# Query parts earlier, and the hidden layer turned by DMA, in an attention and feed-forward kernel

## The edit

In the narrow path `q_low(i + 1)` moves from behind `latent_out` to behind `rope_low` on VectorE. In the feed-forward stage the rounding becomes two ScalarE passes, the second writing bf16 to a new buffer `hq16`, and two DMA transposes a tile replace `turn_h` and `hT_out`. The roundings move into the next tile's silus; the output product is cut into halves of 8 matmuls, one between the pairs of `gate_val`; `finish` and `scale_o` move behind the second chunk on VectorE, and `split_sx` ahead of `scatter_y` on GpSimd. The narrow path becomes the first block of the branch, and the feed-forward code stands in both blocks; TensorE's loop there runs one tile a turn instead of two.

```diff
+            def phase2():                                    # sync
+                ...
+                def turn_h(t, n):
+                    sp.wait_ge(S["hq_ready"], 2 * t + n + 1)
+                    wait(sp, S["down_half"], 2 * t - 1 + n)
+                    sp.dma_start_transpose(hqT[:, 8 * n:8 * n + 8, :], hq16[:, 1024 * n:1024 * n + 1024]).then_inc(S[f"hqT_ready{n}"], 16)
+                for t in range(T):
+                    for n in range(2):
+                        turn_h(t, n)
...
-            with sp.If(spread > 0):                          # the same on every engine
+            with sp.If(spread < 1):
+                phase1(1)
+                phase2()
+            with sp.Else():
                 phase1(WMAX)
-            with sp.Else():
-                phase1(1)
+                phase2()
...
-            def turn_h(t, par):                              # tensor
-                ...
-            def down(t):
-                ...
+            def down(t, n):
+                if n == 0:
+                    wait(pe, S["y_ready"], t)
+                pe.wait_ge(S[f"hqT_ready{n}"], 16 * (t + 1))
+                for k in range(8 * n, 8 * n + 8):
                     mm = nc.tensor.matmul(ps_o[:, :], hqT[:, k, :], tern_o[:, k, :], start=(k == 0), stop=(k == FK - 1))
+                mm.then_inc(S["down_half"], 1)
-            def ffn(t, par, first=False, last=False):
-                if not first:
+            def ffn(t, behind=2, last=False):
+                if behind:
                     gate_val(t, 0)
-                    turn_h(t - 1, 1 - par)
+                if behind == 2:
+                    down(t - 2, 1)
                 gate_val(t, 1)
                 if not last:
                     turn_xq(t + 1)
-                if not first:
-                    down(t - 1)
+                if behind:
+                    down(t - 1, 0)
...
-            def hT_out(t, b):                                # scalar
-                ...
             def hq_out(t, par, n):
                 act.wait_ge(S["sh_done"], t + 1)
                 half = h_sb[par][:, n * 1024:(n + 1) * 1024]
-                nc.scalar.activation(half, half, ACT.Identity, scale=sh, bias=magic[:, 2:3]).then_inc(S["hq_ready"], 1)
+                nc.scalar.activation(half, half, ACT.Identity, scale=sh, bias=magic[:, 0:1]).then_inc(S["h_round"], 1)
+                act.wait_ge(S["h_round"], 2 * t + n + 1)
+                wait(act, S[f"hqT_ready{n}"], 16 * t)
+                nc.scalar.activation(hq16[:, n * 1024:(n + 1) * 1024], half, ACT.Identity, bias=magic[:, 1:2]).then_inc(S["hq_ready"], 1)
             def ffn(t, par, first=False, last=False):
                 if not first:
+                    hq_out(t - 1, 1 - par, 0)
                     silu(t, 0)
                 silu(t, 1)
                 if not first:
-                    hT_out(t - 1, 0)
-                    hT_out(t - 1, 1)
+                    hq_out(t - 1, 1 - par, 1)
                 silu(t, 2)
                 silu(t, 3)
                 if not last:
                     xqT_out(t + 1)
-                hq_out(t, par, 0)
-                hq_out(t, par, 1)
...
                             rope_low(i, g + 1)               # vector, attention
+                            if g == 2 and not last:
+                                q_low(i + 1)
...
-                        if u % W == 0 and g == 2 and not last:
+                        if u % W == 0 and g == 2 and not last and W > 1:
                             q_low(i + 1)
...
             def ffn(t, par, ended=2, turn=True, norms=True): # vector
-                if ended == 2:
-                    finish(t - 2)
-                if ended:
-                    scale_o(t - 1)
                 if turn:
                     quant_x(t + 1)
                 chunk(t, par, 0)
...
                 max_h(t, par, 1)
+                if ended == 2:
+                    finish(t - 2)
+                if ended:
+                    scale_o(t - 1)
                 if norms:
                     stats(t + 2, S["bn2"], S["aggr2"], S["veps2"])
                 chunk(t, par, 2)
```

More of the change, by code:

```diff
@@ L88, in build @@
         vo_banks = (ps_s[0], ps_s[1], ps_pt, ps_out)
-        ps_g, ps_v, ps_tr = (ps_qa, ps_s[0]), (ps_qb, ps_s[1]), (ps_pt, ps_ol)
+        ps_g, ps_v = (ps_qa, ps_s[0]), (ps_qb, ps_s[1])
         ps_o, ps_xt = bank[6:8]
@@ L157, in build @@
         h_sb = [vof[:, 2048 * n:2048 * n + 2048] for n in range(2)]
-        h_low = [h.bitcast(F16).rearrange("p (n two) -> p n two", two=2)[:, :, 0] for h in h_sb]
         s_sb = [vof[:, 4096 + 512 * n:4608 + 512 * n] for n in range(2)]
         hqT = vof[:, 5120:6144].bitcast(BF16).rearrange("p (k n) -> p k n", k=FK)
+        hq16 = vof[:, 6144:7168].bitcast(BF16)
         stf = stage[:, :, :].rearrange("p m c -> p (m c)")
@@ L280, in build @@
             s_ready h_ready mh_part mh_done dh_done sh_done op_last
-            hq_ready tr_done hqT_ready o_done so_ready xb_ready y_ready""".split()
+            h_round hq_ready hqT_ready0 hqT_ready1 down_half so_ready xb_ready y_ready""".split()
         S = {n: sem(n) for n in names}
@@ L350, in phase1 @@
                 tile(T - 1)
+            def phase2():
+                sp.wait_ge(S["ql_done"], T * NG)
+                sp.wait_ge(S["qr_done"], T * NG)
+                sp.dma_start(ob_sb, out_b.partition_broadcast(P)).then_inc(S["bias_ld"], 16)
+                def turn_h(t, n):
[5 more added lines that the diff above has]
+                        turn_h(t, n)
             sp.wait_ge(S["uqk_ps"], NG)
@@ L354, in _ @@
             spread = sp.value_load(flag_i[0:1, 0:1], min_val=0, max_val=4 * T)
-            with sp.If(spread > 0):
+            with sp.If(spread < 1):
+                phase1(1)
+                phase2()
+            with sp.Else():
                 phase1(WMAX)
-            with sp.Else():
-                phase1(1)
-            sp.wait_ge(S["ql_done"], T * NG)
-            sp.wait_ge(S["qr_done"], T * NG)
-            sp.dma_start(ob_sb, out_b.partition_broadcast(P)).then_inc(S["bias_ld"], 16)
+                phase2()
         @block.tensor
@@ L631, in gate_val @@
                         mm.then_inc(S[done], 1)
-            def turn_h(t, par):
[L634 to L640, removed]
-            def down(t):
[L643 to L646, removed]
+            def down(t, n):
[3 more added lines that the diff above has]
+                for k in range(8 * n, 8 * n + 8):
                     mm = nc.tensor.matmul(ps_o[:, :], hqT[:, k, :], tern_o[:, k, :], start=(k == 0), stop=(k == FK - 1))
-                mm.then_inc(S["o_done"], 1)
-            def ffn(t, par, first=False, last=False):
-                if not first:
+                mm.then_inc(S["down_half"], 1)
+            def ffn(t, behind=2, last=False):
+                if behind:
                     gate_val(t, 0)
-                    turn_h(t - 1, 1 - par)
+                if behind == 2:
+                    down(t - 2, 1)
                 gate_val(t, 1)
@@ L656, in ffn, with phase2 @@
                     turn_xq(t + 1)
-                if not first:
-                    down(t - 1)
+                if behind:
+                    down(t - 1, 0)
+            def phase2():
+                pe.wait_ge(S["out_added"], T)
+                ffn(0, behind=0)
+                ffn(1, behind=1)
+                with pe.Fori(2, T - 1) as t:
+                    ffn(t)
+                ffn(T - 1, last=True)
+                down(T - 2, 1)
+                down(T - 1, 0)
+                down(T - 1, 1)
             pe.wait_ge(S["flag_ready"], 1)
             spread = pe.value_load(flag_i[0:1, 0:1], min_val=0, max_val=4 * T)
-            with pe.If(spread > 0):
+            with pe.If(spread < 1):
+                phase1(1)
+                phase2()
+            with pe.Else():
                 phase1(WMAX)
[L664 to L676, removed]
+                phase2()
         @block.scalar
@@ L892, in silu @@
                 nc.scalar.activation(s_sb[c % 2], ps_g[c % 2][:, :], ACT.Silu, scale=sgv[:, 0:1]).then_inc(S["s_ready"], 1)
-            def hT_out(t, b):
[L895 to L898, removed]
             def hq_out(t, par, n):
@@ L916, in ffn, with phase2 @@
                     xqT_out(t + 1)
-                hq_out(t, par, 0)
-                hq_out(t, par, 1)
+            def phase2():
+                ffn(0, 0, first=True)
+                ffn(1, 1)
+                with act.Fori(1, T // 2 - 1) as i:
+                    ffn(2 * i, 0)
+                    ffn(2 * i + 1, 1)
+                ffn(T - 2, 0)
+                ffn(T - 1, 1, last=True)
+                hq_out(T - 1, 1, 0)
+                hq_out(T - 1, 1, 1)
             act.wait_ge(S["flag_ready"], 1)
             spread = act.value_load(flag_i[0:1, 0:1], min_val=0, max_val=4 * T)
-            with act.If(spread > 0):
+            with act.If(spread < 1):
+                phase1(1)
+                phase2()
```

(47 more changed lines are left out.)

## The computation

```python
def attention(q, kv, seg_id, ...):              # q = layernorm(x)
    kv_c, q_c = kv @ W_kvc, q @ W_dq            # 128 and 192 wide
    q_nope, q_rope = q_c @ W_uq, rope(q_c @ W_qr)
    k_nope, v, k_rope = kv_c @ W_uk, kv_c @ W_uv, rope(kv_c @ W_kr)
    scores = (q_nope . k_nope + q_rope . k_rope) * scale
    good = (k_ids <= seg_id) & (k_ids >= seg_id - 8)
    attn = softmax(where(good, scores, -1e30))
    return (attn @ v) @ W_o

def bit_linear(x, w, b):                        # x rounded to 8 bits by row, w to -1, 0, 1
    ...
def ffn(x, ...):
    gate = silu(bit_linear(x, gate_w, gate_b))
    val = bit_linear(x, val_w, val_b)
    return bit_linear(gate * val, out_w, out_b)

x = x + attention(layernorm(x), ...)
x = x + ffn(layernorm(x), ...)
```

## The kernel as it stood

| what | value |
| --- | --- |
| time, median of 3 runs | 782.66 us (782.63 to 782.8) |
| the profiled execution: its own time, its span | 782.4 us, 780.6 us |
| busy over the span | TensorE 89%, VectorE 75%, ScalarE 63%, GpSimd 44% |
| 200 to 300 us (attention), 100 us long: TensorE, VectorE, ScalarE, GpSimd busy | 95.07, 82.22, 63.99, 54.41 us |
| 640 to 680 us (feed-forward), 40 us long: the same | 39.34, 31.36, 25.49, 12.73 us |
| granted TensorE clock in both stretches | 1.00 |
| DMA transpose of the probabilities (128x1024, 16 bits), issue to landing | 3.1 us |

### Profiler output for the unedited kernel

One profiled execution on the slowest core, in us unless ns is written; L12 is line 12 of the kernel. 1 busy time (PEld: TensorE's weight loads), 2 busy tenths in 40 slices (PEclk: granted clock), 3 DMA queues, 4 the chain that ended last, 5 costly groups with the idle time before them and its releaser, 6 DMA issues.

```text
span 780.6 us, 17967 instructions
## 1 busy us (share of the span) xinstructions
PE 697.1 (89%) x6033; PEld 431.0 (55%) x6058; DVE 589.1 (75%) x1373; ACT 492.4 (63%) x1147; POOL 344.0 (44%) x570
## 2 busy tenths in 40 slices
PE   3865969999999999899999999998879999999994
PEld 1343466676666666566666666666334444444442
DVE  6667777887888887788887888887377777777752
ACT  0655556666576566487787787786546666656562
POOL 2054045565565466365465456454222323333331
PEclk9985899999999999999999999999999999999998
DMA  9976014424324414414414424433200000000000
GB/s 306 356 247 186 3 35 112 104 70 127 109 47 128 121 34 128 122 35 128 122 34 128 121 47 121 115 66 96 49 1 14 28 13 27 27 13 27 13 28 27
DMA packets 89428, 68.54 MB, mean 88 GB/s; under 512 B 71728, under 2 KB 74928, under 8 KB 89264
## 3 DMA queue, kind: packets, MB, share of 16 engines
q1 hardware_dynamic: 86064, 57.63, 26.7%
q0 software_dynamic: 3328, 10.49, 4.5%
HBM read 47.08 MB, written 4.19 MB: 66 GB/s over the span
## 4 chain that ended last, share of the span: by engine, by line
PE 30%; issue 21%; POOL 19%; ACT 13%; DVE 12%; SPq 2%; DMA 1%; POOLq 1%; ACTq 0%; DVEq 0%; another core or an unknown queue 0%
PE bank L629 14%; PE bank L647 7%; POOL tA L1005 5%; POOL pr_all L1036 5%; POOL qrt L1008 4%; ACT pr_all L830 3%; ACT win L799 2%; POOL cs_sb L979 2%; DVE win L1414 2%; PE bank L461 2%; DVE tB L1407 2%; PE bank L638 2%; DVE x_all L1550 1%; DMA vo<-in_ctxT 1%; PE bank L624 1%
## 5 line engine op out<-in xcount | busy, mean ns | idle before, releaser
L552 PE MATMUL bank<-vo,win 128*128 128x512 f16 x768 | 176.2, 379 | 4.0 <-DVE win L1414 4.0
L830 ACT ACTIVATE pr_all<-bank,nm,factors 128x96 f32<-128x96 f32 x256 | 106.9, 427 | 103.4 <-DVE nm L1443 103.4
L552 PEld LDWEIGHTS bank<-vo,win 128*128 128x128 f16 x768 | 73.0, 98 | 80.9 <-DVE win L1414 5.2
L1005 POOL TENSOR_TENSOR tA<-tA,tB 128x256 f32<-128x256 f32 x64 | 49.9, 780 | 153.6 <-DVE tB L1407 153.6
L629 PE MATMUL bank<-tern,xnT 128*128 128x512 bf16 x495 | 113.6, 380 | 1.7 <-issue 1.1
L1414 DVE TENSOR_TENSOR win<-bank,win 128x512 f16<-128x512 f32 x64 | 44.3, 692 | 69.9 <-ACT win L799 69.9
L629 PEld LDWEIGHTS bank<-tern,xnT 128*128 128x128 bf16 x512 | 47.5, 98 | 60.1 <-issue 7.3
L1040 POOL TENSOR_TENSOR psplit<-pr_all,psplit 128x384 f16<-128x384 f32 x64 | 58.5, 914 | 48.8 <-ACT psplit L805 48.8
L1585 DVE SCALAR_TENSOR_TENSOR vo<-bank,small,vo 128x512 f32<-128x512 f32 x64 | 47.9, 750 | 39.4 <-PE bank L629 34.4
L500 PE MATMUL bank<-qcs,projw 128*128 128x128 f16 x768 | 75.3, 220 | 0.0
L892 ACT ACTIVATE vo<-bank,small 128x512 f32<-128x512 f32 x64 | 43.8, 685 | 41.3 <-PE bank L629 41.2
(11 more groups left out here) (239 smaller groups left out, 1631.3 us busy)
## 6 DMA issues: line engine op xcount, KB each, us to landing
stage<-in_gate SPq DMA_DIRECT2D x16, 512.0 KB, 4.1
stage<-in_val SPq DMA_DIRECT2D x16, 512.0 KB, 4.8
stage<-in_outw SPq DMA_DIRECT2D x16, 512.0 KB, 5.7
vo<-in_ctxT SPq DMA_DIRECT2D x4, 1024.0 KB, 10.6
tern<-in_wo SPq DMA_DIRECT2D x1, 4096.0 KB, 24.6
stage<-in_uqT SPq DMA_DIRECT2D x1, 1536.0 KB, 14.6
x_all<-in_itok SPq DMA_DIRECT2D x1, 1024.0 KB, 5.2
pt_sb<-psplit SPq DMA_TRANSPOSE x64, 3.1
```

The lines of the kernel that those rows point to most:

```text
L552: mm = nc.tensor.matmul(ps_out[:, :], ol[u % 2][:, q, j, :], vo[:, h, w, :], start=(h + w + q == 0), stop=(h == H - 1 and w == 1))
L830: ins = nc.scalar.activation(pr[u % 2][:, j * KW:(j + 1) * KW], ps_s[u % 2][:, j * KW:(j + 1) * KW], ACT.Exp, scale=sexp, bias=nm[u % 2][: ...
L1005: nc.gpsimd.tensor_tensor(tA[:, :, :], tA[:, :, :], tB[:, :, :], ALU.add).then_inc(S["rope_sum"], 1)
```

## Timing with the edit

The kernel now needs 2.9% less time.

| what | before | after |
| --- | --- | --- |
| time, median of 4 runs each | 782.64 us (781.62 to 782.8) | 759.92 us (758.05 to 761.87) |
| ratio, 95% interval | | 0.9713 (0.9678 to 0.9747) |
| span of the profiled execution | 780.6 us | 760.0 us |

What follows compares the result with a forecast made beforehand. TensorE was taken to bound both phases, 95% busy in attention and 98% in feed-forward. 782.7 - 9 (attention) - 10 (feed-forward) + 3 (end) = 766 us, range 755 to 776.

Steps and rivals of the forecast that it cites:

- Attention: Attention stretch: TensorE's 13.3 us of waits for the second low-query subtraction, 0.95 us in each of 14 tiles, should go; 9 us saved.
- a third comes back: Attention: the next group's scores, which hang on VectorE and GpSimd, will take back a third of the removed wait.
- Feed-forward: Feed-forward tiles: 16 transposes of 1.06 us leave TensorE for the DMA; 11.8 us expected a tile, 10 us saved in 14.
- The loop: Feed-forward tile: roundings, silus, products, maxima, finish and statistics through ScalarE and VectorE sum to about 11.7 us, above TensorE's 11.4.
- the 11.4: Feed-forward tile: what TensorE alone would need, about 11.4 us, once the 16 transposes leave it.
- The end: Last tile: two-pass rounding and a 3.1 us transpose replace two evictions before the last half product; about 3 us lost.
- The series: Last tile: rounding in two passes, then a 3.1 us transpose, one after the other before the last half product.
- The place of the branches I count as nothing: Branch between narrow and wide path: where its blocks stand was given no effect, 0 us in the sum.

## Afterwards

### Why the prediction was right in its sum, and where its steps missed

The forecast was 766 us in a range of 755 to 776, faster; the kernel takes 759.92 us where it took 782.64. The main cause is that TensorE, busy 95.07 of 100 us in attention and 39.34 of 40 in the feed-forward stage, lost a wait in the one and work in the other: with the queries' low part moved alone the kernel won 10.0 us (ratio 0.9872), with the feed-forward part alone 6.8 (0.9913). A third part, forecast as nothing, gave 3.9 us (0.9950).

- *Attention: 13.3 us of waits go, a third comes back, 9 us saved.* The mechanism was right. The two short subtractions run in VectorE's idle time, the projection waits no more, and attention shrank from 473.9 to 463.6 us, to 463.4 with this move alone. What comes back was also seen: the scores' wait for VectorE's low rope part rose from 4.3 to 11.5 us. These waits do not subtract to the 10.3 us won, since other waits shrank too.

- *Feed-forward: 16 transposes of 1.06 us leave TensorE, which would then need 11.4 us a tile, but a loop of roundings, silus, products and maxima holds the tile at 11.8 us; 0.75 a tile, 10 us.* The tile came out at 11.60 us in place of 12.57, and 12.1 us were won in the profiled execution (1.7 more in one where the first tiles kept the full clock). The loop was the mis-sized term. It exists, as VectorE's products now wait 11.1 us for silu between 600 and 720 us, but it does not bind: TensorE shows no wait there, and 16 idle transposes put back on it (0.89 us from the first to the matmul behind them) gave 0.80 us a tile back and 11.4 us over the stage. Nor is the 0.2 us above 11.4 the loop's. From start to start the transposes had taken 1.16 us (12.57 less this is the 11.4; less the 1.06 named beside it, it is 11.5), and the output product, cut in two, takes 3.74 us where it took 3.55: 12.57 - 1.16 + 0.19 = 11.60, all of it TensorE's own work.

- *The end: two rounding passes and a transpose of 3.1 us in series, 3 us lost.* The end lost 6.4 us, 13.6 to 20.0. From the first rounding to the first of the last matmuls it is 7.8 us where it was 3.4. The series was seen rightly, but the transpose that TensorE waited for took 5.24 us to land, not 3.1. It ran together with a second one and with the scatter of an output tile; that they slowed each other is likely, but was not tried. And TensorE's clock was left out: TensorE had nothing to do for 7.0 us, the granted clock fell to 0.50, the 1.2 GHz level, for the first nine of the last 16 matmuls, and the 16 took 5.50 us in place of 3.61. With 30 idle matmuls to keep TensorE busy until then, they took 3.62 us and the clock stayed at 1.00.

- *"The place of the branches I count as nothing."* This is the step that failed. Before, TensorE stood idle for 6.59 us at the branch to the second block, with no engine as releaser; with the narrow path first, that is 0.60 us, and with this edit alone the kernel won 3.9 us. Why the entry costs so much is argued, not shown: the list of DMA queues points at instruction fetches, 6 packets of one queue around the branch before, 2 after, and 2 with this edit alone. The Trainium skill, "Runtime: NRT & Kernel Launch", section "Instruction fetch mechanics", says that a taken branch to a target outside the fetched window waits for a DMA fetch of that page; the 6.59 us and the packets agree. The 6.59 us stood in the trace before the change, among the idle times that end with "issue". The other half of that change, the feed-forward code in both blocks, was counted rightly: with that code once behind the branch the kernel took 0.9685 of before, no more than with it twice (0.9713), although the engines then pass over the wide block.

So the forecast lay 6 us too high. The profiled execution was 20.6 us shorter where 16 had been forecast: three wins were larger (attention by 1, feed-forward by 2, the branch by 5 us) and the loss at the end was 4 us larger; the errors partly cancelled, and that part of the agreement is luck. The 5 us of the branch are what this pair of executions shows up to the first query projection: 6.0 us less idle time and 0.4 less behind it, against a stretch ahead of the branch that took 1.2 us longer after. The median of the runs, 759.92, is 2 us below that execution's 761.87.

### What to carry to other kernels

When a share of busy time near 98% suggests that one engine bounds a stage, move work off that engine and test it by putting idle work back: 0.89 us put back per tile lengthened the tile by 0.80. Read the idle times that end with "issue" as carefully as those that end with an engine, above all at a branch: put the path that runs in the first block. And price the end of a pipeline by itself: a transfer that is hidden in every tile stands bare in the last one, and here TensorE came back from that wait at half its clock.

### What the runs showed of the hardware

- Entering the second block of a branch cost TensorE 6.07 to 6.59 us of idle time in the three kernels that run the narrow path there, and 0.6 in the five where it is the first block. Going past the unused wide block later, behind the narrow path, shows no cost up to the next bias product: 474.4 us of attention, where 473.9 and 474.3 stood with nothing to pass over. Why this is so much cheaper was not tried; TensorE waits there for VectorE's last sum in any case. With the feed-forward code in both blocks the part behind the last `finish` took 9.2 to 9.4 us in three kernels, and 8.6 in the five with it once.
- A DMA transpose of 128x1024 16-bit values from one on-chip buffer to another landed in 3.0 us (the median) in the middle of the stage (640 to 664 us); at the end, where two ran close together with a scatter that took 5.2 us in place of 2.8, they took 5.2 and 3.8 us.
- After 7.0 us without work, TensorE ran the first nine of its next matmuls of 512 columns at a granted clock of 0.50 (745.2 to 749 us), the lower of its two levels, 1.2 and 2.4 GHz, and the rest at 0.97. Over the wait and then the 16 matmuls, the windows of the kernel after (window, its length, busy us and count of the five engines, clock, DMA share, GB/s):

```profile
738.00:745.20 7.20, 0.22 (x2) 0.00 (x0) 0.96 (x2) 4.08 (x4) 1.39 (x3) 0.80 0.65 110
745.20:750.80 5.60, 5.50 (x16) 1.94 (x16) 0.02 (x1) 0.00 (x0) 0.00 (x0) 0.65 0.05 11
```
